# The attention body laid out on 64x64 quadrants of TensorE, with a new order of steps

**Profile.** The page is one execution under the profiler, slowest core; times in us unless marked ns, Lnnn a source line. Parts: engine busy times, 40 slices in busy tenths (PEclk is TensorE's granted clock), DMA queues, the critical chain, the costliest instruction groups (busy, mean ns, idle before and its releaser), DMA issues. The chain is left out here.

```text
span 446.0 us, 12458 instructions
## 1 busy us (share of the span) xinstructions
PE 393.5 (88%) x4510; PEld 242.6 (54%) x4510; DVE 293.8 (66%) x1179; ACT 147.5 (33%) x522; POOL 185.8 (42%) x323
## 2 busy tenths in 40 slices
PE   0269999999999999799999999999999998999970
PEld 0235665565565566365565665655665664655640
DVE  4727567776778676656678676876768764676641
ACT  2323234234334333133234234233334232344220
POOL 7030243353544545315454445345453453353244
PEclk9999999899999999679999899999999996999965
DMA  8000011111120121110210111210210110110001
GB/s 271 16 10 17 24 38 29 28 38 33 35 54 24 28 54 32 29 46 5 55 28 28 49 26 30 55 28 22 54 37 20 49 39 26 47 34 22 21 18 37
DMA packets 26156, 17.13 MB, mean 38 GB/s; under 512 B 4848, under 2 KB 25328, under 8 KB 25968
## 3 DMA queue, kind: packets, MB, share of 16 engines
q1 hardware_dynamic: 26096, 16.32, 13.7%
HBM read 6.87 MB, written 4.72 MB: 26 GB/s over the span
## 5 line engine op out<-in xcount | busy, mean ns | idle before, releaser
L378 PE MATMUL bankS<-qbd,k 128*64 128x512 f32 x288 | 84.3, 667 | 4.2 <-DMA qbd<-q 2.3
L406 PEld LDWEIGHTS bankO<-vp,A 64*64 64x64 f32 x2304 | 74.3, 137 | 15.6 <-issue 15.6
L683 DVE TENSOR_TENSOR A<-bankS,cst 128x512 f32<-128x512 f32 x72 | 49.4, 686 | 49.9 <-PE bankS L378 49.8
L406 PE MATMUL bankO<-vp,A 64*64 64x17 f32 x2304 | 81.4, 210 | 0.0
L822 POOL TENSOR_TENSOR rn<-ve,minus_half 128x3 f32<-128x3 f32 x24 | 26.4, 1099 | 119.3 <-DVE ve L716 119.3
L837 POOL TENSOR_TENSOR rn<-ve,minus_half 128x3 f32<-128x3 f32 x24 | 21.7, 905 | 94.6 <-DVE ve L716 94.6
L421 PE MATMUL bankX<-bias_vd,ones_b 128*128 128x408 bf16 x206 | 40.9, 337 | 0.0
L553 ACT ACTIVATE o<-bankT 128x128 f32<-128x128 f32 x72 | 19.8, 275 | 62.9 <-PE bankT L415 61.9
L845 POOL TENSOR_SCALAR y<-h,sc,rn 128x128 f32<-128x128 f32 x72 | 38.2, 542 | 4.2 <-issue 3.8
L430 PEld LDWEIGHTS state<-vp,ktok 64*64 64x64 f32 x576 | 15.2, 133 | 43.9 <-issue 41.0
L770 DVE SCALAR_TENSOR_TENSOR tt<-o,rr,rows 128x128 f32<-128x128 f32 x72 | 21.0, 347 | 26.0 <-POOL rr L832 26.0
(11 more groups left out here) (101 smaller groups left out, 688.4 us busy)
## 6 DMA issues: line engine op xcount, KB each, us to landing
qbd<-q SPq DMA_DIRECT2D x192, 24.0 KB, 1.9
result<-y SPq DMA_DIRECT2D x48, 96.0 KB, 2.3
h<-in_txt SPq DMA_DIRECT2D x32, 96.0 KB, 2.5
pix<-in_patches SPq DMA_DIRECT2D x1, 1024.0 KB, 6.3
h<-in_txt SPq DMA_DIRECT2D x16, 64.0 KB, 2.4
rows<-in_rows SPq DMA_DIRECT2D x1, 388.0 KB, 3.4
cst<-in_constants SPq DMA_DIRECT2D x1, 356.0 KB, 7.3
wts<-in_weights SPq DMA_DIRECT2D x1, 324.0 KB, 6.6
```

Of the source, the lines that this page charges most:

```text
L378: mm = pe.matmul(bankS[t % 2][C * half:C * half + C, :], k[r][:, x0:x0 + C], qbd[r][:, :, x0:x0 + C], start=True, stop=True)
L406: mm = pe.matmul(nd_ps[rows_, W1E * hd:W1E * hd + W1E], A[j][rows_, hd, :], vp[r][rows_, j, hd, :], start=(first and hd == 0), stop=(hd == ...
L683: dve.tensor_tensor(A[j][:, :, :], bankS[t % 2][:, :].rearrange("p (h l) -> p h l", h=H), cst_of["mask"][:, None, :].broadcast_to([P, H, C ...
```

**Starting point.**

| what | before |
|---|---|
| time, median of 3 runs | 437.35 us |
| span of the profiled execution | 446.0 us |
| PE busy | 393.5 us (88%) |
| PE weight loads busy | 242.6 us (54%) |
| DVE busy | 293.8 us (66%) |
| ACT busy | 147.5 us (33%) |
| POOL busy | 185.8 us (42%) |
| granted TensorE clock, mean (1 is 2.4 GHz) | 0.945 |

**Computes.**

```python
# tokens: 64 image patches (16x16 pixels) per picture, 16 pictures; then 512 text tokens of width 128
g  = patches @ noisy(W1).T + noisy_b1
h0 = (g * tanh(softplus(g)) * (patches @ noisy(W2).T + noisy_b2)) @ W3.T + W3_b + pos_encoding
h  = concatenate([h0, txt], axis=1)                 # (16, 576, 128)
x  = layernorm(h)
q, k, v = split(x @ qkv_w.T + qkv_b)                # 8 heads of width 16
q, k = (elu(q) + 1) / 4, elu(k) + 1
L  = log(0.9 + 0.1 * sigmoid(x @ decay_w.T + decay_b))
cum = clip(cumsum(L, axis=1), -50, 50)
kd, qd = k * exp(-cum), q * exp(cum)
num = einsum(qd, cumsum(outer(kd, v)))              # causal linear attention
den = einsum(qd, cumsum(kd)) + 1e-6
out = (num / den) @ out_w.T + out_b
h  = h + out * rsqrt(mean(out * out) + 1e-8) * norm_scale
h  = h + layernorm(h)                               # what is left of the last block for these inputs
```

**Modification.** The channels of q and k are ordered so that heads 0 to 3 and heads 4 to 7 lie in the two halves of the partitions. Scores, sums, state and the turning of the outputs are then made of products whose weights are 64x64 quadrants: picture by half of the heads. The mask is no multiplication on VectorE any more: a bf16 product adds -3e38 in the place of later tokens, and ScalarE's Relu moves the scores out of PSUM. The denominators' small constant is put into the sums by a product (`open_sums`). Division, turn and projection are done once for a group instead of once for a chunk. Biases of q, k, v and the decay and the mean of the layer norm are folded into the weights, with ones added to x; q and k need no Relu on ScalarE. The fillers are gone. The image tokens are made in three blocks of 1, 3 and 4 pairs, with ScalarE's Mish function, before and inside the first steps. The steps are a plain Python loop of 26 without a hardware loop; the last outputs are split over ScalarE, VectorE and GpSimd and stored on two queues.

```diff
-                def scores(pair, c, r, j):
...
-                    for half in (0, 1):
-                        x0 = P * j + C * half
-                        mm = pe.matmul(bankS[t % 2][C * half:C * half + C, :], k[r][:, x0:x0 + C],
-                                       qbd[r][:, :, x0:x0 + C], start=True, stop=True)
+            def scores(g, j):
...
+                if T > 0:
+                    pe.wait_ge(s_A, T)
...
+                for hh in (0, 1):
+                    ch = slice(C * hh, C * hh + C)
+                    for half in (0, 1):
+                        x0 = P * j + C * half
+                        pe.matmul(sc_ps[C * half:C * half + C, hh, :], k[r][ch, x0:x0 + C], qbd[r][ch, :, x0:x0 + C],
+                                  start=True, stop=False, skip_group_check=True)
+                for hh in (0, 1):
+                    ch = slice(C * hh, C * hh + C)
+                    for half in (0, 1):
+                        mm = pe.matmul(sc_ps[C * half:C * half + C, hh, :], ident_b[ch, ch],
+                                       neg_b[ch, None, :].broadcast_to([C, HB, C]), start=False, stop=True,
+                                       skip_group_check=True)
+            def open_sums(g):
...
+                for half in (0, 1):
+                    tok = slice(C * half, C * half + C)
+                    den = nd_ps[:, half, :].rearrange("p (t h e) -> p t h e", t=TILES, h=HB)
+                    for hh in (0, 1):
+                        mm = pe.matmul(den[rows_of(half, hh), :, :, E], eps_i[tok, tok],
+                                       vp[r][tok, :, HB * hh:HB * hh + HB, E], start=True, stop=False,
...
-                            pe.matmul(dst, q[r][:, x0:x0 + C], S[j][:, half, :], start=True, stop=False,
...
+                    for hh in (0, 1):
+                        ch = slice(C * hh, C * hh + C)
+                        mm = pe.matmul(nd_ps[rows_of(half, hh), half, SB * j:SB * j + SB], q[r][ch, x0:x0 + C],
+                                       S[j][ch, half, :], start=False, stop=False, skip_group_check=True)
...
-                    for hd in range(H):
-                        for half in (0, 1):
-                            rows_ = slice(C * half, C * half + C)
-                            mm = pe.matmul(nd_ps[rows_, W1E * hd:W1E * hd + W1E], A[j][rows_, hd, :],
-                                           vp[r][rows_, j, hd, :], start=(first and hd == 0), stop=(hd == H - 1),
+                for h4 in range(HB):
+                    for half in (0, 1):
+                        tok = slice(C * half, C * half + C)
+                        c0 = SB * j + W1E * h4
+                        for hh in (0, 1):
+                            mm = pe.matmul(nd_ps[rows_of(half, hh), half, c0:c0 + W1E], A[j][tok, hh, h4, :],
+                                           vp[r][tok, j, HB * hh + h4, :], start=False, stop=(h4 == HB - 1),
...
-                pe.transpose(oT_ps, on[j][:, :], cst_of["ident"]).then_inc(s_oTps, 1)
+                for j in range(TILES):
+                    for hh in (0, 1):
+                        for half in (0, 1):
+                            rw = rows_of(half, hh)
+                            mm = pe.matmul(oT_ps[C * hh:C * hh + C, half, C * j:C * j + C],
+                                           on[g % GROUPS][rw, half, j, :], cst_of["ident"][rw, rw], start=True,
...
-                    for _ in range(count):
-                        pe.matmul(bankX[:, 0:TILES * VD], ones_b[:, :], bias_vd[:, :, :], start=True, stop=True)
...
-                pe.matmul(bankV[:, 0:TILES * VD], ones_b[:, :], bias_vd[:, :, :], start=True, stop=False,
+            for c in STEPS:
+                n, m, a = c + 1, c - 1, c + 2
+                new, cur, old, ahead = 0 <= n < N_GROUPS, 0 <= c < N_GROUPS, 0 <= m < N_GROUPS, a < N_GROUPS
+                if cur:
+                    open_sums(c)
+                    add_state(c, 0)
+                    inter(c, 0)
+                if new:
+                    make_q(n)
+                    make_v(n)
+                if cur:
+                    scores(c, 1)
+                    intra(c, 0)
+                    add_state(c, 1)
+                    inter(c, 1)
+                    scores(c, 2)
+                    intra(c, 1)
+                if new:
+                    make_k(n)
...
+                if cur:
+                    add_state(c, 2)
+                    inter(c, 2)
+                if old:
+                    turn(m)
+                if new:
+                    cumulate(n)
+                if cur:
+                    intra(c, 2)
+                if new:
+                    turn_k(n)
...
+                if old:
+                    project(m)
...
+                if ahead:
+                    turn_x(a)
+                if new and c >= 0:
+                    scores(n, 0)
```

On ScalarE and VectorE:

```diff
-                    dve.tensor_tensor(A[j][:, :, :], bankS[t % 2][:, :].rearrange("p (h l) -> p h l", h=H),
-                                      cst_of["mask"][:, None, :].broadcast_to([P, H, C]), ALU.mult).then_inc(s_A, 1)
+                act.activation(A[j][:, :, :, :].rearrange("p b h l -> p b (h l)"), sc_ps, ACT.Relu).then_inc(s_A, 1)
-                    act.activation(rq[nr][:, :], q_ps, ACT.Relu, bias=col["bq"]).then_inc(s_qer, 1)
-                    dve.scalar_tensor_tensor(q[nr][:, :], eq[nr][:, :], 1.0, rq[nr][:, :], ALU.min,
+                    dve.scalar_tensor_tensor(q[r][:, :], eq[r][:, :], 1.0, xqk_ps, ALU.min, ALU.max).then_inc(s_q, 1)
...
+                dve.tensor_tensor(S[(j + 1) % TILES][:, :, :], st_ps,
+                                  cst_of["blocks"][:, None, :].broadcast_to([P, 2, SB]), ALU.mult).then_inc(s_S, 1)
...
+                    dve.wait_ge(s_nd, TILES * (c + 1))
+                    dve.reciprocal(rden[c % GROUPS][:, :, :], nd_he[:, :, :, E]).then_inc(s_on, 1)
...
+                act.activation(gm[:, P * p0:P * (p0 + n)], gate_ps[i][:, 0:P * n], ACT.Mish,
+                               bias=bias12[:, 0:1]).then_inc(s_mish, 1)
```

More of the change, by code:

```diff
@@ L35 @@
 H = 8
+HB = H // 2
 E = D // H
@@ L52, with state_copies, build @@
 DEN_EPS = 1e-6 * E ** 0.5
[L55 to L58, removed]
-WTS_N = 4 * D + VD
[L60 to L67, removed]
+NEG = -3e38
+CST = {}
+_at = 0
+for _n, _w in (("U", C), ("ident", P), ("neg", C), ("blocks", SB), ("own", HB), ("pos", P)):
+    CST[_n] = (_at, _w)
+    _at += _w
+CST_N = _at
+WTS = {"q": (0, D), "k": (D, D), "vd": (2 * D, VD), "o": (2 * D + VD, D), "w3": (3 * D + VD, D)}
+WTS_N = 4 * D + VD
+QKVD = 2 * D + VD
+COL = {n: i for i, n in enumerate(["b1", "sb1", "eo1", "b2", "sb2", "eo2", "ei1a", "ei1b", "ei2a", "ei2b"])}
+ROW = {"o": (0, D), "w3": (D, D), "ns": (2 * D, D)}
+ROW_N = QKVD + 3 * D
+IMAGE = [(0, 1), (1, 3), (4, 4)]
+def state_copies(T):
+    return 8 * (T // CHUNKS) + min(T % CHUNKS, CHUNKS - 1)
+def build(nc, txt, patches, cst_in, wts_in, noisy_w, noisy_sw, cols_in, rows_in, eo_in, out):
     with ExitStack() as ctx:
@@ L88, in build @@
         w_of = {n: wts[:, a:a + w] for n, (a, w) in WTS.items()}
-        row_of = {n: rows[:, a:a + w] for n, (a, w) in ROW.items()}
+        wf_of = {n: wf[:, WTS[n][0]:WTS[n][0] + WTS[n][1]] for n in ("q", "k", "vd")}
         col = {n: cols[:, i:i + 1] for n, i in COL.items()}
@@ L96, in build @@
         minus_half = sb("minus_half", [P, TILES])
+        minus_one = sb("minus_one", [P, 1])
+        base = sb("base", [P, 1])
+        all_ones = sb("all_ones", [P, P])
         ones_b = sb("ones_b", [P, P], BF16)
[L99 to L114, removed]
+        ident_b = sb("ident_b", [P, P], BF16)
+        neg_b = sb("neg_b", [P, C], BF16)
+        part = [sb(f"part{i}", [P, D], BF16) for i in range(3)]
+        rest = [sb(f"rest{i}", [P, D]) for i in range(2)]
+        bias_o = sb("bias_o", [P, D], BF16)
+        pos_b = sb("pos_b", [P, D])
+        gm = sb("gm", [P, BATCHES * C])
+        u = sb("u", [P, BATCHES * C])
+        himg = sb("himg", [P, PAIRS, D])
         def ring(name, shape, dt=F32):
@@ L220, in build @@
         block = ctx.enter_context(nc.Block())
[L225 to L275, removed]
@@ L304, in load @@
                     sp.dma_start(h[slot][half * C:half * C + C, j0:TILES, :],
[L305 to L315, removed]
-                        sp.wait_ge(s_zero, 1)
-                    for hd in range(H):
[L318 to L326, removed]
-                    for half in (0, 1):
-                        sp.dma_start(final[2 * pm + half][:, TILES * r:TILES * r + TILES, :],
-                                     y[r][half * C:half * C + C]).then_inc(s_out[r], 16)
@@ new lines, in image_inner, with image_h @@
+            def image_inner(i):
+                p0, n = IMAGE[i]
+                for kt in range(2):
+                    mm = pe.matmul(inner_ps[i][:, 0:P * n], w12[:, 2 + kt, :], pix[:, kt, P * p0:P * (p0 + n)],
+                                   start=(kt == 0), stop=(kt == 1))
+                mm.then_inc(s_ips, 1)
```

(206 more changed lines are left out.)

813 lines of the change are left out of this document (408 added, 405 removed).

**Estimate beforehand.** TensorE was taken to bound the middle. Terms of 3.05 us less a step, to 13.25 us, give 73 us over 24 steps; start and end give some 5 us: 437 - 78 = 359 us, range 332 to 392.

**Effect.** Run time went down by 40.1%.

The new kernel took 262.94 us, the median of 4 runs (261.97 to 264.07), against 437.69 us (436.75 to 440.02) for the kernel before: a ratio of 0.599, 95% interval 0.5958 to 0.6023. Of the runs further down, two with the mask on VectorE (314.7 and 327.8 us) and one without fillers (479.4 us) lay over 1.5% above their kernel's fastest, at a lower granted clock, and are left out of the medians.

What follows compares the result with a forecast made beforehand.

Steps and rivals of the forecast that it cites:

- The direction and the limit: Whole kernel: faster by over 1% with chance 0.93; TensorE bounds the middle, no other engine near 13 us a step.
- the mask's leaving VectorE: Steps: the mask leaves VectorE, and no other engine comes near 13 us a step; no separate saving given.
- The step that failed most: 64x17 products of a group: 32 records, 35 ns each, set by loading; nothing to a third less, say 0.3 us.
- the opening of the sums: Each step: open_sums, together with the turn in twelve pieces, adds 0.5 us.
- the turn of the outputs in twelve pieces: Each step: the turn in twelve pieces, together with open_sums, adds 0.5 us.
- Scores and mask: Three chunks a step: scores of 1.01 us halve on quadrants, mask's product adds some 0.15; 1.05 us less.
- Product with the state: Each chunk: from 0.38 to about 0.28 us, the cost of the state update's eight records; 0.3 us less a step.
- Fillers: Each step: the fillers go, 1.4 us less, counted without their overlap.
- Image and bias products of the steps: Each step: image products and bias products leave the steps, about 0.5 us less.
- The start and the end: First 30 and last 21 us: some 5 us back through shorter image-token chains and split last outputs.
- The step before: Middle of the kernel before: a step lasts 16.3 us, and 24 of them are 391 us.
- The way to a slower kernel: Steps without fillers wait, clock stays low: TensorE's 13 us a step become over 20, kernel about 530 us; slower 0.05.

**Why the prediction was wrong.**

The main cause of the measured outcome: TensorE sets a step's length before and after (idle for 0.67 of 16.9 us, then for 0.06 of 9.25 us), and its step went from 16.9 to 9.25 us. About half of these 7.65 us, 3.75 us, are the quadrants, with some gain of clock in it: products with 64x64 weights in four different quadrants in turn halve the scores (1.01 to 0.48 us a chunk, before the mask's 0.11), the 64x17 products (1.04 us a chunk to between 0.44 and 0.70) and the product with the state (1.03 to 0.46 us a step). With the 64x17 products put back on two diagonal quadrants the new kernel took 295.5 us and not 262.9; with the scores put back on 128x64 weights it took 324.3 us, of which 38 us are the scores' products. The product with the state was not put back, nor were the first two together, so for that product, and for the sum, the cause is argued from the rows. Another 2.15 us a step are fillers and waits, gone together.

Point by point:

- The direction and the limit were right: TensorE bounds the middle and no other engine came to 13 us a step. But the mask's leaving VectorE mattered more than the forecast needed: with the mask back there, the kernel took 308.4 us, with TensorE waiting for it once a step.
- The step that failed most: the 64x17 products were taken to be held at 35 ns a record by the loading of weights, whatever the picture of quadrants, for 0.3 us less a step. They fell by 1.55 us. The evidence was misread: two groups of rows that gave 35 ns a record, the 64x17 products in two quadrants and the state update with its 68 columns in four, were taken for one limit of loading. The same 64x17 products took 41 ns a record one quadrant at a time, 32 in two diagonal ones, 26 in two with the same rows, and 14 to 17 in four.
- The same mistake sized the opening of the sums (the product that puts in the denominators' constant) and the turn of the outputs in twelve pieces at 0.5 us more. The turn fell by 0.20 us, the opening costs 0.09 us.
- Scores and mask: 1.05 us less was forecast, 1.63 came. That the scores would halve was right; the mask's product costs 0.11 us a chunk and not 0.15, and the rest is that the scores before took 3.40 us a step in the mean and not 3 x 1.01, 6.0 of the 6.3 us above that in 17 steps where the clock was at its lower level.
- Product with the state: 0.3 us less was forecast, from the pace of the state update. It was 0.57.
- Fillers: 1.4 us less was forecast for leaving them out. As a number of this change it comes out, 1.54 us, but by luck, as it is no cost of its own. The kernel before without its fillers took 473.8 us and not 439.7, at a clock of 0.85 in the middle. They could go here because TensorE's waits went with them, from 0.67 to 0.06 us a step, and that gain was not in the sum. Where waits came back without fillers, in the new kernel with the mask on VectorE, the clock fell to 0.93.
- Left out of the sum without a reason: the sums of the decays (0.37 us), one bias product for three projections (0.30), the state update (0.19) and q, k and the transposes (0.19). None is large; together they are 1 us a step, 25 us of the kernel.
- Image and bias products of the steps: 0.5 us was forecast, 0.58 came. The start and the end: 5 us was forecast, some 9 came.
- The step before was read from one step, 16.3 us; the mean of the profile is 16.9, which hid 0.6 us of the misses.
- The way to a slower kernel, a clock that falls for want of fillers, is real, as the run without them shows, but the new order of steps left no waits for it.

The misses all have one sign: 1.25 us for the 64x17 products, 0.6 for scores and mask, 0.3 for the state's product, 0.6 for turn and opening, 0.75 for fillers and waits, 1.0 for small groups, 0.1 for image and bias products. That is 4.6 us a step; less the 0.6 us by which the step before was read too short it is the 4.0 us between a step of 13.25 and one of 9.25 us, and over 24 steps the 96 us from 359 to 263 us.

**What to carry to other kernels.**

When TensorE bounds a kernel of many small products, place them so that successive ones lie in four different 64x64 quadrants, and look at the order as well as at the shapes: the order of the same products was worth some 50 us here (262.9 us against 316.9, of which about 4 are a stretch at the lower clock). Take a pace per record only from rows with the same quadrants in the same order, and the length of a step from many steps. Judge fillers by what TensorE would do in their place: where it waits, leaving them out costs clock, and they go once the order of steps has left no waits, for which the engine that frees the banks must be quick enough at that place in its program.

**What was not expected of the hardware.**

The pace of the same 64x17 float32 products by their order, for one record in the middle of a run: 41 ns with all of a quadrant's products in a row, 32 ns with two diagonal quadrants in turn, 26 ns with two quadrants of the same rows in turn, and 14 to 17 ns with four. Why the diagonal pair is slower than the pair with the same rows stays open: its two products write one PSUM bank from different rows of the array, and no run gave them a bank each. The 24 records of the turn, 0.35 us, show 15 ns as well, on another shape.

Leaving the fillers out made the kernel before 34 us slower: 1.54 us a step of products went, and 2.89 us came, 1.29 of waits and 1.60 of longer products at the lower clock.
